# First attention: strided keys, the second exponential in PSUM, three half batches in flight

**Profile.** The page is one execution under the profiler, slowest core; times in us unless marked ns, Lnnn a source line. Parts: engine busy times, 40 slices in busy tenths (PEclk is TensorE's granted clock), DMA queues, the critical chain, the costliest instruction groups (busy, mean ns, idle before and its releaser), DMA issues. The chain is left out here.

```text
span 805.8 us, 16102 instructions
## 1 busy us (share of the span) xinstructions
PE 655.0 (81%) x5159; PEld 499.9 (62%) x5159; DVE 556.2 (69%) x1129; ACT 505.4 (63%) x1146; POOL 328.2 (41%) x308
## 2 busy tenths in 40 slices
PE   4367665658999999996899788978888597899990
PEld 2245444437878878885677577857777464566660
DVE  7689898996587888777874777877979434233332
ACT  3677777736788878884454688877777542344440
POOL 4546555584023332200430454466484413433232
PEclk9757788856999999999899899999999989899995
DMA  4695443411499996200300021121220010211105
GB/s 124 147 225 134 77 104 75 90 15 53 117 164 182 169 185 119 62 22 26 117 0 1 9 85 49 49 63 57 58 62 13 23 35 30 57 42 40 39 22 156
DMA packets 121735, 62.43 MB, mean 77 GB/s; under 512 B 66099, under 2 KB 110006, under 8 KB 121537
## 3 DMA queue, kind: packets, MB, share of 16 engines
q1 hardware_dynamic: 98112, 46.37, 24.4%
q10 hardware_dynamic: 21280, 10.95, 9.3%
q0 software_dynamic: 2272, 4.24, 1.6%
HBM read 41.11 MB, written 19.83 MB: 76 GB/s over the span
## 5 line engine op out<-in xcount | busy, mean ns | idle before, releaser
L1020 DVE TENSOR_TENSOR b_in_lo<-b_inner,b_in_hi 128x512 fp32r<-128x512 f32 x128 | 99.2, 809 | 40.4 <-ACT b_in_hi L956 40.3
L968 ACT ACTIVATE b_inner<-b_up,b_b_now 128x512 f32<-128x512 f32 x128 | 87.5, 687 | 32.0 <-PE b_up L721 30.6
L1826 ACT ACTIVATE f_expd<-f_s,f_negmax 128x128 f32<-128x128 f32 x256 | 90.9, 379 | 11.7 <-DVE f_negmax L1886 11.6
L600 POOL TENSOR_TENSOR a_prob<-a_expd,a_rtotal 128x1024 f32<-128x1024 f32 x32 | 75.7, 2364 | 54.3 <-DVE a_rtotal L514 53.0
L1683 POOL TENSOR_TENSOR f_prob<-f_expd,f_rtotal 128x512 f32<-128x512 f32 x64 | 66.7, 1041 | 75.8 <-DVE f_rtotal L1894 73.2
L956 ACT ACTIVATE b_in_hi<-b_inner 128x512 fp32r<-128x512 f32 x128 | 79.8, 632 | 0.0
L2182 DVE TENSOR_TENSOR d_inner<-d_relu,d_u 128x512 f32<-128x512 f32 x39 | 26.8, 687 | 71.0 <-PE d_u L2076 68.6
L2048 POOL DMA_INDIRECT expert_rows<-d_y,d_rows x39 | 38.0, 974 | 84.2 <-DVE d_y L2189 82.7
L511 DVE TENSOR_REDUCE a_total<-a_expd 128x64 f32<-128x1024 f32 x32 | 62.8, 1964 | 9.5 <-ACT a_expd L553 9.5
L712 POOL TENSOR_TENSOR b_w_hi<-b_w,b_zeros 128x512 fp32r<-128x512 f32 x14 | 21.6, 1540 | 108.8 <-PE b_down L721 57.0
L1734 PE MATMUL f_t<-ident,f_prob 128*128 128x128 f32 x256 | 42.4, 290 | 23.5 <-POOL f_prob L1683 22.7
(11 more groups left out here) (276 smaller groups left out, 1715.4 us busy)
## 6 DMA issues: line engine op xcount, KB each, us to landing
routed_rows<-b_empty ACTq DMA_DIRECT2D x1, 8385.0 KB, 88.3
b_gate_rows<-gate_rows SPq DMA_DIRECT2D x8, 1024.0 KB, 14.6
kn<-k_parts SPq DMA_DIRECT2D x16, 288.0 KB
qn<-q_parts SPq DMA_DIRECT2D x16, 288.0 KB
b_w<-in_W_dram SPq DMA_DIRECT2D x14, 256.0 KB, 15.9
d_rows<-routed_rows SPq DMA_DIRECT2D x39, 65.0 KB, 1.8
qk<-in_Wg_dram SPq DMA_DIRECT2D x8, 256.0 KB, 2.8
qk<-in_Wu_dram SPq DMA_DIRECT2D x8, 256.0 KB, 3.1
```

The lines of the kernel that those rows point to most:

```text
L600: g.tensor_tensor(prob[:, b, :, half * HT:half * HT + HT], expd[:, b, half, :, :], rtotal[:, half, :].unsqueeze(1).broadcast_to([P, H, HT] ...
L968: a.activation(inner[:, k % 2, c, :], up_ps[:, c, :], ACT.Gelu, bias=b1_now[:, b, c:c + 1]).then_inc(innered, 1)
L1020: v.tensor_tensor(in_lo[:, k % 2, c, :], inner[:, k % 2, c, :], in_hi[:, k % 2, c, :].bitcast(F32), ALU.subtract).then_inc(in_lo_done, 1)
L1826: ins = a.activation(expd[:, q, j, :], s_ps[:, q, j, :], ACT.Exp, bias=negmax[:, q, j:j + 1], accum_out=total[:, q, j:j + 1])
```

**Timings so far.**

| | us |
|---|---|
| median of three runs | 805.93 |
| the profiled execution | 807.56 |
| its span in the trace | 805.8 |
| first to last start of the 32 exponentials (L553) | 43.5 to 164.2 |
| start of the next stage, the first experts' matmuls (L719) | 182.8 |
| one product on GpSimd (L600), mean | 2.36 |
| TensorE's wait for values (L463) in the stage | 16.3 |

**Task.**

```python
def _L0_xattn_ref(q, k, v, Wq, bq, Wk, bk, Wv, bv, Wo, bo):
    N, T, HID, H = (2, 256, 128, 16)
    D = HID // H                                   # 8
    n, t, _ = q.shape                              # 16, 128
    qh = (q @ Wq + bq).reshape(n, H, t, D)
    kh = (k @ Wk + bk).reshape(n, H, t, D)
    vh = (v @ Wv + bv).reshape(n, H, t, D)
    scores = jnp.einsum('nhtd,nhsd->nhts', qh, kh) / jnp.sqrt(jnp.float32(HID))
    attn = jax.nn.softmax(scores, axis=1)          # over the heads
    out = jnp.einsum('nhts,nhsd->nhtd', attn, vh).reshape(n, t, H * D)
    return out @ Wo + bo

x = x + _L0_xattn_ref(_layernorm(x, axis=-1), ctx_1024, ctx_1024, ...)
```

**Change tried.** Keys are stored in an order (the context comes permuted from outside) in which one head's keys lie 16 elements apart, and TensorE loads them with that stride from the tile the transfer wrote; ScalarE's rearrangement and its tile are gone, and the key tile has four buffers. ScalarE takes the exponential twice: into SBUF for GpSimd and in place in PSUM for VectorE's sum. Scores have three slots instead of two; the mixed values and the projection have one bank each instead of two. The bias is added to x batch by batch on GpSimd between the products, not in one operation ahead. Two of the first sends go out on ScalarE's queue. The loops are unrolled.

```diff
-    src = keep["v_dram"][bass.ds(n, 1)].rearrange("n (h b) (l d) -> (b l) (n h) d", b=RT, d=DH)
+    src = keep["v_dram"][n].rearrange("(b h) (l d) -> l b h d", b=RT, d=DH)
...
-        expd = sb("a_expd", [P, 2, 2, H, HT])
+        expd = sb("a_expd", [P, KEPT, H, HT])
-        s_ps = ctx.enter_context(nc.psum_tensor("a_s", [P, 2, H, HT], F32))
-        o_ps = ctx.enter_context(nc.psum_tensor("a_o", [P, 2, 4, T], F32))
-        y_ps = ctx.enter_context(nc.psum_tensor("a_y", [P, 2, GT], F32))
+        s_ps = ctx.enter_context(nc.psum_tensor("a_s", [P, SLOTS, H, HT], F32))
+        o_ps = ctx.enter_context(nc.psum_tensor("a_o", [P, 4, T], F32))
+        y_ps = ctx.enter_context(nc.psum_tensor("a_y", [P, GT], F32))
...
+                    if i >= SLOTS:
+                        t.wait_ge(summed, i - SLOTS + 1)
+                    keys = kn[:, n % KEYS, :, :].rearrange("k l (b h) -> k (l b) h", h=H)
                     for h in range(H):
-                        ins = t.matmul(s_ps[:, half, h, :],
-                                       kh[:, b, h, :, :],
-                                       qn[:, b, half * HJ:half * HJ + HJ, cols],
+                        ins = t.matmul(s_ps[:, i % SLOTS, h, :], keys[:, :, h],
+                                       qn[:, n % 2, half * HJ:half * HJ + HJ, cols],
...
-                    v.tensor_reduce(total[:, half, :], expd[:, b, half, :, :].rearrange("p h t -> p t h"),
+                    v.tensor_reduce(total[:, i % 2, :], s_ps[:, i % SLOTS, :, :].rearrange("p h t -> p t h"),
                                     AX.X, ALU.add).then_inc(summed, 1)
...
+                    a.activation(expd[:, i % KEPT, :, :], s_ps[:, i % SLOTS, :, :], ACT.Exp,
                                  scale=float(D) ** -0.5).then_inc(exped, 1)
+                    a.activation(s_ps[:, i % SLOTS, :, :], s_ps[:, i % SLOTS, :, :], ACT.Exp,
+                                 scale=float(D) ** -0.5).then_inc(exped_again, 1)
...
-                    a.activation(kh[0:KS, b, :, :, :],
-                                 kn[:, b, :, :].rearrange("k l (h b) -> k h b l", b=RT),
-                                 ACT.Copy).then_inc(keyed, 1)
...
+                send(a, keep, 1, "q")
+                send(a, keep, 1, "v")
+                for i in range(HALVES):
+                    if i % 2 == 0 and i // 2 >= 2:
+                        copy_out(i // 2 - 2)
+                    exponentials(i)
...
-                g.tensor_tensor(x[:], x[:], bo_rows[:].unsqueeze(1).broadcast_to([P, NB, D]),
-                                ALU.add).then_inc(biased, 1)
+                def add_bias(n):
+                    g.tensor_tensor(x[:, n, :], x[:, n, :], bo_rows[:], ALU.add).then_inc(biased, 1)
```

More of the change, by code:

```diff
@@ L120 @@
 KS = DH * PARTS * PARTS
+KEYS = 4
 def project_layer0(nc, io, keep):
@@ L158, in _ @@
             def _(sp):
-                sp.dma_start(ctxT[:], io["ctxT"]).then_inc(ctx_in, 16)
+                sp.dma_start(ctxT[:], io["ctxT0"]).then_inc(ctx_in, 16)
                 sp.dma_start(wk[:], io["Wk0"]).then_inc(w_in, 16)
@@ L270, in _ @@
                 v.memset(keep["qn"][:], 0.0).then_inc(rows_zero, 1)
-                v.memset(keep["kh"][:], 0.0).then_inc(rows_zero, 1)
+                v.memset(keep["kn"][:], 0.0).then_inc(rows_zero, 1)
                 v.memset(keep["val"][:], 0.0).then_inc(rows_zero, 1)
@@ L324, in load_keys @@
                      ap=[[PIECES * T, PARTS * DH], [D * T, PARTS], [1, PIECES * T]])
-    eng.dma_start(keep["kn"][:, b, :, :], rolled).then_inc(keep["k_in"][b], 16)
+    eng.dma_start(keep["kn"][0:KS, b, :, :], rolled).then_inc(keep["k_in"][b], 16)
 def attend_layer0(nc, io, keep):
@@ L335, in attend_layer0 @@
     HJ = PIECES // 2
+    HALVES = 2 * NB
+    SLOTS = 3
+    KEPT = 4
     with ExitStack() as ctx:
@@ L341, in sem @@
             return nc.alloc_semaphore(n)
-        x, ident, kh, kn, qn, val = (keep[name] for name in ("x", "ident", "kh", "kn", "qn", "val"))
+        x, ident, kn, qn, val = (keep[name] for name in ("x", "ident", "kn", "qn", "val"))
         k_in, q_in, val_in = keep["k_in"], keep["q_in"], keep["val_in"]
@@ L353, in attend_layer0 @@
         oT = sb("a_oT", [P, 2, T])
-        s_ps = ctx.enter_context(nc.psum_tensor("a_s", [P, 2, H, HT], F32))
-        o_ps = ctx.enter_context(nc.psum_tensor("a_o", [P, 2, 4, T], F32))
-        y_ps = ctx.enter_context(nc.psum_tensor("a_y", [P, 2, GT], F32))
+        s_ps = ctx.enter_context(nc.psum_tensor("a_s", [P, SLOTS, H, HT], F32))
+        o_ps = ctx.enter_context(nc.psum_tensor("a_o", [P, 4, T], F32))
+        y_ps = ctx.enter_context(nc.psum_tensor("a_y", [P, GT], F32))
         rows = keep["rows0"]
-        rows_ps = s_ps[:, 0, :, :].rearrange("p (c h) t -> p c (h t)", c=2)
+        rows_ps = s_ps[:, 2, :, :].rearrange("p (c h) t -> p c (h t)", c=2)
         biased, identr_done = sem("a_biased"), sem("a_identr_done")
-        keyed = sem("a_keyed")
-        scored, maxed, shifted, exped = sem("a_scored"), sem("a_maxed"), sem("a_shifted"), sem("a_exped")
+        scored, maxed, shifted = sem("a_scored"), sem("a_maxed"), sem("a_shifted")
+        exped, exped_again = sem("a_exped"), sem("a_exped_again")
         summed, inverted, probed = sem("a_summed"), sem("a_inverted"), sem("a_probed")
@@ L364, in attend_layer0 @@
         oT_in = [sem("a_oT_in0"), sem("a_oT_in1")]
[L369 to L381, removed]
         with nc.Block() as block:
@@ L385, in _, with shuffle @@
             def _(sp):
-                def shuffle(n, b):
+                def shuffle(n):
+                    b = n % 2
                     sp.wait_ge(ot_done, n + 1)
@@ L393, in shuffle @@
                                      ).then_inc(oT_in[b], 16)
[L396 to L402, removed]
-                        sp.wait_ge(keep["kqv_out"][1], SENT)
[L404 to L407, removed]
-                        sp.wait_ge(scored, 2 * n + 2)
[L409 to L414, removed]
+                send(sp, keep, 1, "k")
+                load_keys(sp, keep, 2, 2)
+                for n in range(NB):
+                    if n == 1:
+                        sp.wait_ge(keep["kqv_out"][1], SENT)
+                    if n + 3 < NB:
+                        if n + 3 >= KEYS:
+                            sp.wait_ge(scored, 2 * (n + 3 - KEYS) + 2)
+                        load_keys(sp, keep, n + 3, (n + 3) % KEYS)
+                    if n + 2 < NB:
+                        sp.wait_ge(scored, 2 * n + 2)
+                        load_queries(sp, keep, n + 2, n % 2)
+                    if n >= 2:
+                        shuffle(n - 2)
+                        load_values(sp, keep, n, n % 2)
+                    if n < 3:
                         send(sp, keep, 2, "kqv"[n])
-                    if isinstance(n, int) and n == 3:
+                    if n == 3:
                         sp.wait_ge(keep["kqv_out"][2], SENT)
-                    if isinstance(n, int) and n == NB - GB:
+                    if n == NB - GB:
                         w_first, w_first_in = keep["w_first"], keep["w_first_in"]
@@ L424, in body, with scores @@
                                      io["W2"][0].rearrange("(k p) d -> p k d", p=P)).then_inc(w_first_in, 16)
-                loops(sp, body)
-                shuffle(NB - 2, 0)
-                shuffle(NB - 1, 1)
+                shuffle(NB - 2)
+                shuffle(NB - 1)
             @block.tensor
             def _(t):
[L432 to L436, removed]
+                def scores(i):
+                    n, half = i // 2, i % 2
+                    if half == 0:
+                        t.wait_ge(k_in[n % KEYS], 16 * (n // KEYS + 1))
+                        t.wait_ge(q_in[n % 2], 16 * (n // 2 + 1))
+                    if i >= SLOTS:
+                        t.wait_ge(summed, i - SLOTS + 1)
+                    keys = kn[:, n % KEYS, :, :].rearrange("k l (b h) -> k (l b) h", h=H)
@@ L443, in scores, with shift @@
                     ins.then_inc(scored, 1)
-                def shift(n, half):
-                    t.wait_ge(maxed, 2 * n + half + 1)
+                def shift(i):
+                    t.wait_ge(maxed, i + 1)
                     for c in range(2):
-                        ins = t.matmul(s_ps[:, half, 8 * c:8 * c + 8, :], identr[:],
-                                       negmax[:, half, :].unsqueeze(1).broadcast_to([P, 8, HT]),
+                        ins = t.matmul(s_ps[:, i % SLOTS, 8 * c:8 * c + 8, :], identr[:],
+                                       negmax[:, i % 2, :].unsqueeze(1).broadcast_to([P, 8, HT]),
@@ L451, in shift, with mix @@
                                        start=False, stop=True, skip_group_check=True)
                     ins.then_inc(shifted, 1)
-                def mix(n, b, half):
-                    t.wait_ge(probed, 2 * n + half + 1)
+                def mix(i):
+                    n, half = i // 2, i % 2
+                    t.wait_ge(probed, i + 1)
```

(150 more changed lines are left out.)

**Outcome.** The kernel now needs 2.9% less time.

The changed kernel took 782.51 us (median of four runs, 780.11 to 789.76) against 806.63 us of the kernel before in the same comparison: a ratio of 0.9707, with a 95% interval of 0.9667 to 0.9748. The profiled execution took 781.64 us; its span is 779.9 us, 25.9 us shorter than before.

The account below looks back on a forecast made before the run. VectorE was taken to pace the first attention. A pace of 3.35 us a half gains 17 us, the earlier start some 3.5, transfers give back about 3: -17 in sum, so 789 us, range 778 to 801.

Parts of the forecast that it names:

- the earlier start: First attention's start: without the keys' rearrangement the first scores begin some 3.5 us earlier than 39.88 us.
- VectorE bounds the stage: First attention: VectorE sets the 3.89 us pace with 3.81 us of work per half, falling to some 3.0 us.
- a sum as slow in PSUM as in SBUF: Alternative case for VectorE's sum: it costs 1.97 us in PSUM too, only the start is saved, about 802 us.
- The sum in PSUM would cost about 1.2 us: VectorE's sum in the first attention: about 1.2 us instead of 1.97, like the maximum's 1.18 in PSUM.
- 3.35 us a half: Expected pace of the first attention's exponentials, instead of 3.89 us: 31 x 0.54 = 17 us gained.
- the longer loop from maximum to sum: First attention: maximum, shift, two exponentials and sum form a longer loop, one reason the whole 0.8 us won't come through.
- the wait for values: First attention: values still wait on copies and queue issues, as TensorE already did; another reason against the whole 0.8 us.
- The transfers would give back 3 us: First third of the first attention: transfers must fit in less time and give back about 3 us of the gain.
- Strided weight loads as the way to the other side: Scores' key loads at 196 ns each: scores 3.1 us a half, TensorE pacing over 5, near 845 us; slower overall 0.07.
- GpSimd under 2.8 us: First attention: GpSimd's products and the pieces of the bias stay under 2.8 us per half, so GpSimd isn't the bound.

**Why the prediction was right, and where its sizes were off.**

A half here is a half batch of 64 queries, and the pace is the time from one half's first exponential to the next's.

**The outcome.** 789 us was forecast, within 778 to 801; 782.5 us was measured, 24.1 less than before. Two things together caused it, and each was shown by taking it away: VectorE's sum over the heads reads its exponentials from PSUM, where it takes 1.22 us, and no longer from SBUF with a stride of 256 bytes, where it took 1.97; and a third slot of scores lets a half stay in PSUM until it is summed. With the sum's operand alone put back to SBUF the kernel took 799.2 us; what the operand gains came wholly in the last 21 of the 31 steps, 3.05 us each against 3.66 with it put back. With two slots it took 855.9 us, and 802.2 us when TensorE's order was mended so that the wait for the sum didn't stand ahead of the next half's shift. With the old operand, or with two slots in the mended order, 8 to 9 us of the gain were left, about 3 of them the earlier start. That ScalarE no longer rearranges keys was needed as well by an estimate, which no run tested alone: ScalarE was busy 46.10 of 64 us, 2.20 a half, and with the rearrangement's 3.82 us a batch it would need 4.1, more than the pace of 3.26 us reached.

**VectorE bounds the stage: mostly right.** The forecast added up VectorE's instructions to 3.81 of the 3.89 us per half. They overlap a little, so this sum of means was too high: 58.24 busy of 64 us is 3.54 a half. With the old operand, but three slots and no rearrangement, the pace was 3.65 us with VectorE busy 63.38 of 64 us; so about a quarter of a microsecond of the old pace were waits. For a sum as slow in PSUM as in SBUF the forecast gave 802 us, only the start saved; the 799.2 us with the sum back in SBUF is lower, as the rest of the change took such waits away too.

**The sum in PSUM would cost about 1.2 us: right**, 1.22. The Trainium skill, "SBUF — State Buffer", in the section on door 1, the DMA port swizzle, says that SBUF is read in lines of 16 bytes and that each access which crosses to a new line pays; the traces agree, with 1.95 us for the strided sum and 1.22 us for neighbouring numbers in SBUF. The Trainium skill says there of PSUM, with smaller lines, that non-contiguous patterns slow matmuls; VectorE's sum, strided in PSUM, took 1.22 us, no more than over neighbouring numbers in SBUF. A sum over neighbouring numbers in PSUM wasn't run.

**3.35 us a half: the mis-sized term.** The mean was 3.26, made of 3.05 in the last 21 steps and 3.68 in the first ten. The forecast held that the longer loop from maximum to sum and the wait for values would keep 0.35 us above VectorE's 3.0; instead VectorE was busy 60.78 of 64 us in the later part. Why it idled so little isn't shown. TensorE still waited for values, 13.0 us in the stage against 16.3 before. TensorE's part of the loop became shorter: its granted clock from 76 to 140 us was 1.00 (2.4 GHz) against 0.79 before, while it was busy 50.22 us there instead of 40.88, and a matmul of the shift took 0.46 us on average from 60 to 140 us instead of 0.56. But the full clock wasn't a condition: in the changed kernel without the sends of batches 4 to 15 the first ten steps took 3.03 us each at a clock of 0.89.

**The transfers would give back 3 us: right in kind, half the size.** In the first third, where keys, queries and values of batches 4 to 15 are still sent to DRAM, the forecast let the transfers take 3 us of the gain back. Without these sends the first ten steps took 3.03 us instead of 3.68, which makes 6.5 us in the one execution that was traced; that kernel's median, 784.5 us, was no lower. Pace and giving back together were forecast at -14 and measured at -19.8. By itself a pace of 3.05 us over all 31 steps is worth 26 us against the old 3.89, where 17 were forecast: both terms were sized too small, and that their errors partly cancel is luck. The earlier start, forecast at 3.5, was 3.6. The rest of the difference, 2.6 us, lies in stages that the change doesn't touch and that differ as much between executions.

**Strided weight loads as the way to the other side: didn't come.** The forecast's strongest way to a slower kernel was that a strided load of keys costs as much as one of fp32, 196 ns. Here are sixteen loads before and after, both at a granted clock of 1.00:

```profile
155.57 0.52 PEld L439 LDWEIGHTS a_s<-qn,kh 128*128 128x128 bf16 x16 [1.38 <-ACT a_expd L553]
```

```profile
90.65 1.07 PEld L421 LDWEIGHTS a_s<-qn,kn 128*128 128x128 bf16 x16
```

They weren't free: 67 ns instead of 33 each, but that is far from 196, and TensorE, busy 50.22 of 64 us, had the time. The forecast's price for this way, over 5 us a half, doesn't follow from the busy times either: TensorE was busy 40.88 of 64 us before, 2.5 a half, and 2.2 more make 4.7. The Trainium skill, "TensorE: Matmul & The Clock Gate", in the section on weight-path perf modes, says that a fast load of 128 non-fp32 columns may read them packed or strided; the strided loads here stay well below the fp32 ones, so the trace agrees, but they took twice as long as the packed ones.

**GpSimd under 2.8 us: slightly off.** Product and bias took 2.38 + 0.46 = 2.84 us in the 16 halves that have both. GpSimd was busy 52.13 of 64 us, after VectorE the most: it's the next engine in line.

**What to carry to other kernels.**

A strided reduction in SBUF cost 1.6 times one in PSUM or over neighbouring numbers here (1.95 against 1.22 us); where another engine has time, let it leave a second copy where the reducing engine reads cheaply, as moving the stride elsewhere only moves the price. When a buffer is kept longer, count the buffers first, and look at what stands behind the new wait in the order of the engine that waits: here two slots took 855.9 us in one order and 802.2 in the other, a difference of more than twice the gain of the whole change. An average pace hides stages with other limits; read the first third apart from the rest.

**What the runs showed of the hardware.**

Three things weren't expected. The stride's price in SBUF falls on ScalarE's writes (1.90 against 1.02 us for 1024 numbers a partition, 64 bytes apart) even harder than on VectorE's reads (1.95 against 1.22, 256 bytes apart), and less on GpSimd's reads (2.94 against 2.38, 64 bytes apart).

The strided loads of keys took 1.07 us for sixteen at either level of the clock, in stretches with a granted clock of 1.00 and of 0.50 (1.2 GHz); the packed ones took 0.52 and 0.88.

And the clock granted to TensorE in the 64 us from 76 to 140 differed from kernel to kernel, on the whole with the matmuls it was given there: 1.00 (2.4 GHz) with the 1056 of the changed kernel, 0.84 with the 909 of the one with the old operand, 0.79 with the 812 of the kernel before, and 0.55 with the 564 of the kernel before with the sum in PSUM alone. The count alone doesn't set it: the kernel that sums over neighbouring numbers in SBUF had 1.00 with 954, the one without the sends of batches 4 to 15 0.97 with 1000. Every half has the same matmuls, so a higher count is also a faster pace, and no run shows which of clock and pace led. The kernel with the lowest clock of these also had the slowest matmuls: a shift's took 0.70 us in these 64 us, and 0.44 in the changed kernel.
